# Other start points for the attention weight loads and for four residual page loads

### Which function is being tuned?

```python
x = x + 0.5 * ffn(layernorm(x), k0, k1, k2, s0, s1, s2)
x = x + attn(layernorm(x), Wq, Wk, Wv, Wo, bo)
x = x + 0.5 * ffn(layernorm(x), k0, k1, k2, s0, s1, s2)

def ffn(x, ...):                       # k are booleans, weight = +1 or -1
    h = relu(s0 * dense(k0, [x, -x])) * 2     # 2048 -> 4096
    h = relu(s1 * dense(k1, h)) * 2           # 4096 -> 4096
    return s2 * dense(k2, h)                  # 4096 -> 1024

def attn(x, ...):                      # 16 heads of 64, buckets of 64 rows
    q, k, v = x @ Wq.T, x @ Wk.T, x @ Wv.T
    q = softmax(q * 64**-0.25); k = elu(k * 64**-0.25) + 1
    context = cumsum(k_bucket.T @ v_bucket) / (cumsum(sum(k)) + 1e-6)
    context = context shifted by one bucket (the first gets 0)
    return (q @ context) @ Wo.T + bo
```

### What does the change do?

In L2 of hp 1 the GpSimd list changes. Before: Wk, two x1 pages, Wv, a wait for product 2 of the seven (counted from 0), Wq, a third x1 page, a wait for product 5, Wo. After: two x1 pages, Wk, a wait for product 2, Wv, a wait for product 3, Wq, the third x1 page, waits for product 5 and for Wk's landing, Wo. The two x1 pages themselves wait for the end of product 1. In attention the residual pages 4 to 7, which were issued in steps 3 to 6, are issued in steps 4 to 7; their place behind the store of the step stays.

```diff
@@ l2, gpsimd
                 if hp == 1:
                     e.wait_ge(w_cast, 16 * NG)
-                    load_w(wk, 1, wko_in)
                     for t in range(2):
                         load_xa(t)
+                    load_w(wk, 1, wko_in)
+                    e.wait_ge(mmp, p2(1, 2, 3))
                     load_w(wv, 2, wv_in)
-                    e.wait_ge(mmp, p2(1, 2, 3))
+                    e.wait_ge(mmp, p2(1, 3, 3))
                     load_w(wq, 0, wq_in)
                     load_xa(2)
                     e.wait_ge(mmp, p2(1, 5, 3))
+                    e.wait_ge(wko_in, 16)
                     load_w(wo, 3, wko_in)
                     return
@@ attention, gpsimd
                         load_xa(i + 3)
                     if i >= 2:
                         store_x2(i - 2)
-                    if 1 <= i < 4:
+                    if 1 <= i < 8:
                         load_xb(i)
-                    if 4 <= i + 1 < 8:
-                        load_xb(i + 1)
```

### Where does the old version spend its time?

How to read it: one execution, slowest core, us unless ns; L and a number is a source line. 1 busy time by engine, 2 the same in 40 slices (tenths; PEclk the granted TensorE clock), 3 DMA queues, 4 the chain that set the end, 5 groups by cost and what they waited for, 6 DMA issues and landing times.

```text
span 2642.7 us, 40211 instructions; the slowest of 8 cores (2629.9 to 2642.7 us)
## 1 busy us (share of the span) xinstructions
PE 2587.1 (98%) x14392; PEld 1346.9 (51%) x14392; DVE 1383.2 (52%) x1639; ACT 704.2 (27%) x1128; POOL 258.2 (10%) x434
## 2 busy tenths in 40 slices
PE   6999999999999999999999999999999999999997
PEld 3444444444444444444444446767664447676743
DVE  6666666487746663245787433333337243333352
ACT  3444444301511111103555431111111331111110
POOL 0022222200011111001000000000010000000010
PEclk9999999999999999999999999999999999999999
DMA  6765545475067886574633303444487205444572
GB/s 201 162 208 166 181 141 171 149 209 175 25 161 227 220 230 160 117 208 120 131 89 87 96 25 105 148 136 145 135 249 206 103 28 148 132 147 137 146 243 106
DMA packets 217185, 394.59 MB, mean 149 GB/s; under 512 B 72224, under 2 KB 96800, under 8 KB 216224
## 3 DMA queue, kind: packets, MB, share of 16 engines
q1 hardware_dynamic: 172192, 220.55, 31.0%
q0 software_dynamic: 44368, 169.90, 20.7%
q10 hardware_dynamic: 432, 1.57, 0.2%
HBM read 288.40 MB, written 106.95 MB: 150 GB/s over the span
## 4 chain that ended last, share of the span: by engine, by line
PE 93%; DMA 3%; DVE 2%; issue 1%; ACT 1%; DVEq 0%; SPq 0%; POOL 0%; ACTq 0%; POOLq 0%
PE ps L1120 29%; PE ps L1176 15%; PE ps L1245 14%; PE ps L1021 12%; PE ps L1143 11%; PE ps L1277 7%; PE ps L1074 3%; DMA wl<-k2c_scr 2%; DMA xh<-x_in 0%; DMA qtr<-qn 0%; PE ps L1271 0%; PE ps L1292 0%; PE ps L1310 0%; DVE qsm L2214 0%; DVE d0w L1745 0%
## 5 line engine op out<-in xcount | busy, mean ns | idle before, releaser
L1120 PE MATMUL ps<-act,wl 128*128 128x512 f16 x3584 | 774.2, 379 | 2.3 <-DVE act L1774 2.3
L1120 PEld LDWEIGHTS ps<-act,wl 128*128 128x128 fp8e4 x3584 | 350.5, 98 | 425.8 <-issue 3.6
L1143 PE MATMUL ps<-act,wl 128*128 128x512 f16 x1536 | 334.5, 379 | 0.0
L1176 PE MATMUL ps<-act,wl 128*128 128x256 f16 x2048 | 241.9, 273 | 0.0
L1143 PEld LDWEIGHTS ps<-act,wl 128*128 128x128 fp8e4 x1536 | 150.3, 98 | 177.8
L1245 PE MATMUL ps<-wl,act 128*128 128x512 fp8e4 x1024 | 223.5, 379 | 3.1 <-DMA wl<-k2c_scr 3.1
L1021 PE MATMUL ps<-xnf,d0v 128*128 128x512 f16 x1024 | 221.7, 379 | 0.0
L1176 PEld LDWEIGHTS ps<-act,wl 128*128 128x128 fp8e4 x2048 | 200.4, 98 | 26.6
L1421 ACT ACTIVATE act<-ps,deriv 128x512 f16<-128x512 f32 x192 | 131.7, 687 | 197.7 <-PE ps L1021 197.6
L1176 PE MATMUL ps<-ex,wl 128*128 128x256 f16 x1536 | 183.4, 273 | 0.0
L1245 PE MATMUL ps<-wl,hid 128*128 128x512 fp8e4 x768 | 168.5, 381 | 4.7 <-DMA wl<-k2c_scr 4.7
(11 more groups left out here) (188 smaller groups left out, 2588.9 us busy)
## 6 DMA issues: line engine op xcount, KB each, us to landing
wl<-k1c_scr SPq DMA_DIRECT2D x304, 256.0 KB, 3.2
wl<-k1e_scr SPq DMA_DIRECT2D x128, 256.0 KB, 2.8
k1c_scr<-wl POOLq DMA_DIRECT2D x112, 256.0 KB, 2.9
wl<-k2c_scr SPq DMA_DIRECT2D x112, 256.0 KB, 6.2
stg<-k SPq DMA_DIRECT2D x64, 256.0 KB, 6.2
bs<-k1c_scr SPq DMA_DIRECT2D x32, 512.0 KB, 7.7
k1e_scr<-bs POOLq DMA_DIRECT2D x64, 256.0 KB, 6.1
hid_scr<-hst POOLq DMA_DIRECT2D x56, 256.0 KB, 3.1
```

Source lines behind the costliest of these rows:

```text
L1120: m = e.matmul(bank[b], wl1[:, slot(hp, r), c, :], act[:, L1_B[p], c, :], start=(i < 3 and c == 0), stop=(c == 15), skip_group_check=True)
L1143: m = e.matmul(out, wl1[:, slot(hp, r), c, :], act[:, L1_B[p], c, :], start=(c == 0), stop=(c == 15), skip_group_check=True)
L1176: m = e.matmul(out[:, side * 256:side * 256 + 256], wl1[:, slot(hp, r), 8 * side + c, :], src[:, c, :], start=(s < 3 and side == 0 and c = ...
```

### How fast was the old version?

| what | value |
|---|---|
| three timed runs | 2650.34, 2647.75, 2678.43 us (median 2650.34) |
| profiled execution, span of the slowest core (core 2) | 2642.7 us; its own time is not listed apart from the three |
| spans of the eight cores | 2629.9 to 2642.7 us |
| TensorE matmul busy | 2587.1 us, 98% of the span |
| VectorE, ScalarE, GpSimd busy | 1383.2, 704.2, 258.2 us |
| DMA traffic, all of the span | 394.59 MB, mean 149 GB/s |
| chain of work that ended last | TensorE 93%, DMA 3%, VectorE 2% |
| L2 of hp 1 on core 2 | 1113.8 to 1217 us |
| attention on core 2 | from 1217 us |

### What was expected?

TensorE was taken to bound the kernel, with two long stops on core 2. Gains of 5 to 6 and 4 to 7 us sum to 9 to 13 of 2650, the slowest core about 10: 2640 us, range 2632 to 2650.

### What happened to the run time?

About level: a run takes 0.29% less time than it did.

| | before | after |
|---|---|---|
| median of all runs | 2647.75 us | 2640.32 us |
| ratio of the undisturbed runs | | 0.9971, 95% interval 0.9963 to 0.9979 |
| profiled execution: time, slowest core | 2642.7 us span | 2641.55 us, span 2640.0 us (core 7) |
| spans of the cores | 2629.9 to 2642.7 us | 2625.0 to 2640.0 us |
| TensorE matmul busy | 2587.1 us | 2586.7 us |

The change saves 7.7 us of 2650 (0.29%), within 5.6 and 9.8. In some executions the cores of one die show a lower granted clock and take longer; the undisturbed runs are those without this, and every ratio and interval here is taken from them alone. The profiled execution of before was a short one for that kernel: over 17 later runs of it the median span of the slowest core was 2647.5 us, and over the 10 undisturbed ones of the changed kernel it was 2637.9 us.

A forecast was written before the change was run, and what follows sets the result against it.

The forecast's parts named there:

- The stop in attention's step 3: Attention on core 2: TensorE waits 5.89 us for qt behind a late transpose of qn; one page less gains 4 to 7 us.
- The stop in the second half pass's L2: Core 2: 4.71 us wait for a k2c_scr weight chunk goes or leaves about 1 us; gain 5 to 6 us.
- the forecast 9 to 13: Sum of both stops' gains on core 2: 9 to 13 us of 2650.
- Cores with little of the first stop are 10 us shorter, so the slowest gains about 10: Other cores wait less for the L2 chunk (0.3 us on core 0) but are 10 us shorter; slowest gains about 10.
- The way to the slower side: Second half pass's L2: Wk, Wv and Wq, one per product, delay three products' chunks by 3 us each; time 2656 us.

### Why was the prediction right on the whole, and which term was too large?

The measured gain is 7.7 us of 2650 (ratio 0.9971, interval 0.9963 to 0.9979), where about 10 us (2640 us) were forecast; the time was 2640.32 us. That the time itself was met within 0.3 us is luck: the gain came out 2 us short, and the kernel before took 2647.75 us over 13 runs, where the forecast had started from 2650.34 over three. The main cause of the gain is one: attention's step 3 no longer issues two residual pages of 512 KB at once. With that part alone the kernel took 0.9973 of the time before, 7.1 us less; with only the loads of Wk, Wv and Wq moved (the weight part) it took 0.9999 (0.9981 to 1.0018), or 0.9988 without one long run of nine.

- *The stop in attention's step 3, worth 4 to 7 us.* Right, at the upper end: on core 2 attention and the work up to the third half pass's L2 took 7.3 us less. TensorE had idled 3.5 to 7.3 us on every core, for a transpose of qn that landed 10.5 us after its issue (core 2), and eight matmuls behind the idle time took 3.41 us and not 1.90. Afterwards the transpose took 4.3 us, no such stop was left, and the granted clock of the stretch went from 0.86 to 1.00. With the pair of pages put one step earlier the stop moved with it on all eight cores, which ties it to the pair. The weight part has a share too: with it alone, the pair still in place, this stop measured 4.8 to 5.5 us on three cores and only 1.0 to 2.6 on five. The forecast took the two stops for independent; why they are not is open.
- *The stop in the second half pass's L2, worth 5 to 6 us to the end.* The stop went as forecast, from 4.71 us to nothing on core 2 and from 0.3 to 4.3 us to nothing on the rest, and core 2 reached attention 5.8 us earlier. It was Wv that had made the weight chunk late: with Wk left where it was and only Wv and Wq later, no core waited over 0.3 us. But taking the whole of it as gain at the end is the step that was mis-sized. On top of the moved residual pages it is worth about 0.5 us there (0.9973 against 0.9971), give or take 3.4; alone it was worth 0.3 us by the ratio, about 3 without one long run, and at most about 5 by its interval.
- *Where the rest went.* The forecast put the way from attention to the end at no change, without a reason. Up to the third half pass's L2 the slowest core was 13.1 us earlier, at the top of the forecast 9 to 13. There the first chunks of k2c_scr are loaded in a stretch where the DMA engines are 95 to 100% busy. The later core of each pair waited 1.4 to 2.5 us for them in the profiled execution of before, with the pairs 5.5 to 7.5 us apart, and 3.7 to 4.5 us after, with the pairs 1.4 to 2.9 apart; three cores waited another 1.8 to 4.5 us in the fourth half pass. From the start of that L2 to the end a core without such a wait took 681.6 to 681.9 us in each of the seven kernels that have such a core, and each microsecond of waiting added about 1.4: core 7 after waited 8.4 us in all and took 695.1, core 2 before waited 3.1 and took 685.0. With 3 MB of `hid_scr` loads left out of each of the last two half passes the waits of the eight cores fell from 29.4 us in sum to 6.0, and the weight part was worth 4.7 us, clear of noise (1.5 to 8). So the traces show that the early gain is given back in these waits; how many microseconds it comes to over many runs is rough, as the times with and without the cut differ by less than their intervals.
- *Is it tied to the stop?* In the traces of the three kernels that keep the stop in the second half pass's L2 (before, the pages alone, the pair of pages a step earlier) the later cores of the 12 pairs waited 1.4 to 6.7 us, on average 3.7, for chunks in the last two half passes together; in the three without the stop (after, the weights alone, Wv and Wq late) 4.5 to 11.2, on average 7.1. In the fourth half pass 2 of 12 waited against 9 of 12. So the kernels that lose the early stop wait about 3.4 us more later. Each kernel is seen in one execution here.
- *How far the distance of the pair matters* is less sure, and it stays open. Over 24 pairs in the traces of six kernels without the cut, the four that arrived 7.2 us or more apart waited 1.4 to 2.5 us on the later core; of the 20 closer ones, 19 waited 3.7 to 7.7 us and one 1.5. Three of the four wide ones come from one execution, and the distance was never set by itself; nothing tried here holds the cores apart on purpose. By the Trainium skill (HBM Reference, Access) the two cores of a memory domain share its bandwidth, about 358 GB/s each with both streaming. This agrees with the direction: from 1942 to 1962 us cores 0 and 1 moved 298 and 290 GB/s at a DMA share of 0.95 each, below that figure. But in the kernel before, with the two 7.4 us apart, they moved 319 and 288 GB/s over the same stretch, so the rates do not tell the two cases apart, and what one core alone would move no run here shows.
- *"Cores with little of the first stop are 10 us shorter, so the slowest gains about 10".* The spans differ by that much, but not because of the first stop alone: in each of the 10 undisturbed runs of the changed kernel, which has no such stop, the cores of each pair still end 5 to 14 us apart (median 9.5), and which core is the later one changes from run to run. With the 3 MB of loads left out as well it is 0.5 to 8 us (median 2.6), so most of the distance comes from the waits for chunks in the last two half passes.
- *The way to the slower side, Wk, Wv and Wq each delaying the chunks of a product.* It did not happen; no core waited for a chunk in the second half pass's L2. The residual pages came in time as well: no wait for them shows in attention.

### What carries over to other kernels?

When a transfer on another queue decides a wait, count what is issued within some microseconds around it: one 512 KB page less turned a transpose of 10.5 us into one of 4.3. In this kernel a stop that was removed early was worth its length only where the work behind it did not run into a full DMA phase. So look for the next such phase on the path, and take the waits there off the forecast, on the core that arrives last. And judge eight cores by their neighbours: compare each pair's arrivals, not only the slowest core's total. A stretch that takes the same time on every core that does not wait, as the 681.6 us here, shows what each wait costs.

### What did the runs show of the hardware?

- The cores of neighbour pairs fall apart although all run the same program. In every undisturbed run of the changed kernel one core of each pair ended at 2624 to 2635 us and the other at 2632 to 2641. With 3 MB of loads left out of each of the last two half passes the median distance fell from 9.5 to 2.6 us.
- Idle times of TensorE cost more than their length. On core 1 of the changed kernel, with chunk waits of 4.5 us at the third half pass's L2, the way from its start to that of the fourth took 578.5 us, against 571.5 on core 0 with waits of 0.6 us: 7.0 us more for 3.9 us of waiting. Over 64 cores in eight traces a microsecond of waiting in the last two half passes cost about 1.4 us. The granted clock of core 1 over 1942 to 1962 us was 0.83, that of core 0 was 1.00.
- Transposes on the SyncE queue took longer beside large copies on the GpSimd queue. On core 2, beside two pages, a store and an x1 page three transposes took 13.4, 10.5 and 6.6 us, with one page less 7.3, 4.3 and 3.1. By the Trainium skill (DMA: Bandwidth & Descriptors, Queues, rings and completion order) each DMA engine takes turns between its queues packet by packet. The turns themselves no trace here shows.
